# Set-up that begins with the node units on DVE, together with gathered groups of the first phase in bf16 parts

### What is the reference?

```python
h = relu(layernorm(x))                                   # (12500, 96)
for i in range(2):                                       # layer 0, depth 2
    h_self, h_nb = h @ W1[i] + b1[i], h @ W0[i] + b0[i]
    agg = segment_sum(h_nb[src], dst)                    # sum over 200000 edges
    h = concat([h_self, agg]) @ W2[i] + b2[i]
    h = h / std(h, ddof=1)
x = x + h
# then one mean aggregation, three normalized ones with relu between, and
# an edge network: per edge relu([h[src], h[dst]] @ Wm1 + bm1) @ Wm2 + bm2,
# times a mask, summed by dst, and a node network on the sums
```

### Which lines change?

The set-up of DVE is cut into eight functions, which run between the node units instead of ahead of them; only five short operations stay ahead. The loads of x move from SP's queue to ACT's, whose first four are issued at the very start, and the loads of the edge lists move behind those of the weights. `AGG` is cleared by ACT in five pieces instead of by POOL in one. The gathered groups of the first pass are taken from the bf16 parts: each unit stores its parts too, POOL gathers 576 bytes a row instead of 384 into two places instead of four, PE multiplies a bf16 one-hot (as the stationary operand) with 289 columns of parts, DVE sums the three parts, PE turns the sum, and DVE adds it two quads later. `make_group` runs at the third quad of five instead of the first. The two halves of a batch's row numbers are turned one right behind the other, in a bank of the dense blocks. Some work at the end of the first pass is put in another order.

The core of the diff:

```diff
+CLEAR_AT = (0, 6400, 7957, 9514, 11071, N + WIN)
+CONSTANTS = 9 + len(CLEAR_AT) - 1
 PREPARE_AT = {32 * c - 22: c for c in range(1, BATCHES)}
-TURN_BATCH_AT = {-(-(32 * c - 22) // 5) * 5 + 2 + 5 * n: (c, n) for c in range(1, BATCHES) for n in range(2)}
+TURN_BATCH_AT = {32 * c - 18: c for c in range(1, BATCHES)}
...
+        PLACES_0 = GF[:, 0:2 * TPG * PW // 2].bitcast(BF16)
+        GP_0 = [PLACES_0[:, k * TPG * PW:(k + 1) * TPG * PW].rearrange("p (i q) -> p i q", i=TPG) for k in range(2)]
+        WSB_0 = GF[:, TPG * PW:TPG * PW + D + 1]
...
-            for name, dst in (("dst", REL[:, :].bitcast(I32)), ("src", SRC[:, :])):
-                sp.dma_start(dst[:, 0:(GROUPS - 1) * TPG].rearrange("p (g i) -> p g i", i=TPG),
-                             t[name][0:(GROUPS - 1) * GE].rearrange("(g p i) -> p g i", p=P, i=TPG)
-                             ).then_inc(s_edges, 16)
-                sp.dma_start(dst[:, (GROUPS - 1) * TPG:GROUPS * TPG],
-                             t[name][LAST:E].rearrange("(p i) -> p i", i=TPG)).then_inc(s_edges, 16)
             sp.wait_ge(s_const, 4)
             sp.dma_start(dpad[0:1, 2 * P:3 * P], ones[0:1, :].bitcast(I32)).then_inc(s_pad, 16)
+            sp.wait_ge(s_pad, 32)
+            sp.dma_start(t2[T2_BODY:T2_ROWS, 0:P],
+                         bass.AP(dpad.tensor, 0, [[ROW, T2_ROWS - T2_BODY], [1, P]])).then_inc(s_t2, 16)
...
+            for name, dst in (("dst", REL[:, :].bitcast(I32)), ("src", SRC[:, :])):
+                sp.dma_start(dst[:, 0:(GROUPS - 1) * TPG].rearrange("p (g i) -> p g i", i=TPG),
+                             t[name][0:(GROUPS - 1) * GE].rearrange("(g p i) -> p g i", p=P, i=TPG)
+                             ).then_inc(s_edges, 16)
+                sp.dma_start(dst[:, (GROUPS - 1) * TPG:GROUPS * TPG],
+                             t[name][LAST:E].rearrange("(p i) -> p i", i=TPG)).then_inc(s_edges, 16)
...
-            for v in range(UNITS):
-                load_in(v)
...
-            pool.memset(AGG[:, :], 0.0).then_inc(s_const, 1)
-            pool.memset(G[:, :, :, D:D + 1], 1.0).then_inc(s_const, 1)
+            pool.memset(PLACES_0.rearrange("p (k q) -> p k q", q=PW)[:, :, PQ:PW], 1.0).then_inc(s_const, 1)
...
-                if i == 0 and a * GG + g > 1:
+                if i == 0 and a == 0 and g > 1:
+                    pool.wait_ge(f_sum, g + 1)
+                if i == 0 and a:
                     pool.wait_ge(f_sum, a * GG + g - 1)
-                if a == 0:
-                    gather_tile(a, g % PLACE, (DG + g) * TPG + i, i, f_rows[g % PLACE])
-                else:
-                    tile = (DG + g) * TPG + i
-                    pool.indirect_dma_start(GP[g % PLACE][:, i, :], None, part_rows[a % 2],
-                                            bass.IndirectOffsetOnAxis(ap=SRC[:, tile:tile + 1], axis=0)
-                                            ).then_inc(f_rows[g % PLACE], 16)
+                tile = (DG + g) * TPG + i
+                place = GP[g % PLACE][:, i, :] if a else GP_0[g % 2][:, i, 0:PQ]
+                pool.indirect_dma_start(place, None, part_rows[a % 2],
+                                        bass.IndirectOffsetOnAxis(ap=SRC[:, tile:tile + 1], axis=0)
+                                        ).then_inc(f_rows[g % PLACE], 16)
 
             def first_aggregation():
 
-                pool.wait_ge(S["tab"], 16 * done(S, "tab", 0))
+                pool.wait_ge(S["par"], 16 * done(S, "par", 0))
...
+            def load_in(v):
+
+                t0, n, _ = tiles(v % 2, v // 2)
+                if v >= 4:
+                    act.wait_ge(S["xc"], this(S, "xc", 0, v - 4))
+                whole_tiles = min(n, N // P - t0)
+                act.dma_start(u3(XIN[v % 4], whole_tiles), rows_dram(t["x"], t0, whole_tiles)).then_inc(n_in[v % 4], 16)
+                if whole_tiles < n:
+                    act.dma_start(XIN[v % 4][0:N % P, whole_tiles * D:(whole_tiles + 1) * D],
+                                 t["x"][N - N % P:N, :]).then_inc(n_xt, 16)
+
+            for v in range(4):
+                load_in(v)
...
+            def clear_sums(n):
+                c0, c1 = CLEAR_AT[n], CLEAR_AT[n + 1]
+                act.activation(AGG[:, c0:c1], zcol[0:D + 1, 0:1].to_broadcast([D + 1, c1 - c0]), ACT.Copy
+                               ).then_inc(s_const, 1)
+
+            clear_sums(0)
...
+                if phase == 0:
+                    act.dma_start(newparts[0][:, t0 * PQ:(t0 + n) * PQ].rearrange("p (j q) -> p j q", q=PQ),
+                                  PARTS[:, t0 * PW:(t0 + n) * PW].rearrange("p (j q) -> p j q", q=PW)[:, :, 0:PQ]
+                                  ).then_inc(s["par"], 16)
+                    return
...
+                    if v and v + 3 < UNITS:
+                        load_in(v + 3)
                     root(S, 0, v % 2, v // 2)
+                    if 0 < v < len(CLEAR_AT) - 1:
+                        clear_sums(v)
                     store_rows(S, 0, v % 2, v // 2)
+                    if v:
+                        store_parts(S, 0, (v - 1) % 2, (v - 1) // 2)
...
+            node_in()
             act.wait_ge(s_ready, 1)
             n_extra = load(act, ET.Activation, NX[0:1, 0:1], EXTRA)
-            node_in()
...
+            def consts():
+                dve.wait_ge(s_const, 8)
+                link(dve.tensor_copy(IOF[:, :], IOI[:, 0:GROUPS]))
+                link(dve.tensor_copy(IO16[:, :], IOI[:, 0:MW]))
+                link(dve.tensor_copy(PCOL[:, :], IOI[:, MW:MW + 1]))
+                link(dve.tensor_scalar(WL[:, :], IOF[:, 0:BATCHES], float(P), None, ALU.mult))
+                link(dve.tensor_scalar(WL[:, :], WL[:, :], PCOL[:, 0:1], float(WN), ALU.add, ALU.mult))
...
+            def edge_lists():
+                dve.wait_ge(s_edges, 64)
+                link(dve.tensor_copy(REL[:, :], REL[:, :].bitcast(I32)))
+                link(dve.tensor_tensor(REL[:, :].rearrange("p (g i) -> p g i", i=TPG),
+                                       REL[:, :].rearrange("p (g i) -> p g i", i=TPG),
+                                       XTAB[:, 2, :].unsqueeze(2).to_broadcast([P, GROUPS, TPG]), ALU.subtract))
+                link(dve.memset(REL[0:MASKED, (GROUPS - 1) * TPG:GROUPS * TPG], FAR))
+                assert steps[0] == SETUP_DONE
...
+                after = {1: first_rows, 2: starts, 4: lists, 5: lists_out, 6: rows_of_t2, 7: weights, 9: guards,
+                         10: edge_lists}
+                consts()
                 for v in range(UNITS):
+                    if v - 1 in after:
+                        after[v - 1]()
...
-                    if 0 < v <= 6:
-                        row_numbers(v - 1)
+                    if 11 < v <= 17:
+                        row_numbers(v - 12)
                     if v == FIRST_BUILD - 6:
                         prepare(0)
-                    if v == FIRST_BUILD - 4:
-                        turned_batch(0, 0)
-                    if v == FIRST_BUILD - 2:
-                        turned_batch(0, 1)
+                    if v == FIRST_BUILD - 3:
+                        turned_batch(0, PS[:, 3, 0:2 * P])
...
+                def sum_group(g):
+                    dve.wait_ge(f_sum, g + 3)
+                    dve.tensor_reduce(WSB_0[:, 0:D], PS[:, 0, 0:3 * D].rearrange("p (m f) -> p f m", m=3), AX, ALU.add)
+                    dve.tensor_copy(WSB_0[:, D:D + 1], PS[:, 0, 3 * D:3 * D + 1]).then_inc(f_cp, 1)
+
                 def add_group(g):
-                    add(g, 0, g, f_sum, f_acc, rows, first=DG, dense=added["blocks"] + 1)
+                    base = load(dve, ET.DVE, BASE_I[0:1, DG + g:DG + g + 1], N - 1)
+                    dve.wait_ge(f_turn, g + 1)
+                    dve.wait_ge(f_acc, g + 2)
+                    dve.wait_ge(d_add, added["blocks"] + 1)
+                    accumulate(rows, base, PS[0:rows, 0, 3 * P:4 * P]).then_inc(f_acc, 1)
                     added["groups"] += 1
 
                 def make_group(g):
                     if g < GG:
-                        make(g, g % 2, g + 1, f_sum, f_oh, first=DG, places=IOF[:, 0:WIN])
+                        make(g, g % 2, g + 1, f_sum, f_oh, first=DG, places=IOF[:, 0:WIN], tiles_of=OHB)
...
+                        sum_group(q // 5 - 1)
+                    if q % 5 == 2 and q > 5:
                         add_group(q // 5 - 1)
+                    if q % 5 == 3 and q > 5:
                         make_group(q // 5 + 1)
...
+                sum_group(GG - 1)
+                dve.memset(HTS_2[D:D + 1, :], 1.0).then_inc(s_ones, 1)
+                counted()
+                add_block(DB - 1)
                 add_group(GG - 1)
-                dve.memset(HTS_2[D:D + 1, :], 1.0).then_inc(s_ones, 1)
+                dve.wait_ge(b_ev, WINDOWS)
                 can_be_fast()
-                dve.wait_ge(b_ev, WINDOWS)
-                add_block(DB - 1)
                 link(dve.tensor_copy(PLACES, IOF[:, 0:WIN]))
                 last_units(S, 1)
...
```

(164 more changed lines are left out.)

97 lines of the change are left out of this document (19 added, 78 removed).

### What did one profiled run look like?

One profiled execution on the slowest core, in us unless ns is written; L12 is line 12 of the kernel. 1 busy time (PEld: TensorE's weight loads), 2 busy tenths in 40 slices (PEclk: granted clock), 3 DMA queues, 4 the chain that ended last, 5 costly groups with the idle time before them and its releaser, 6 DMA issues.

```text
span 8145.3 us, 154644 instructions
## 1 busy us (share of the span) xinstructions
PE 6968.5 (86%) x53277; PEld 5505.7 (68%) x53277; DVE 3575.0 (44%) x8557; ACT 1559.0 (19%) x3105; POOL 5678.2 (70%) x5834
## 2 busy tenths in 40 slices
PE   1899999899998999899998999899996777777777
PEld 0667667677776777677776777677775666666665
DVE  7777777434443333322222322233334444444443
ACT  2666666311110000000000000000001111111111
POOL 1766666477776777677776777677775777777776
PEclk9999999999999999999999999999998999999999
DMA  5323323466666666666666666666664454454544
GB/s 99 109 99 106 105 99 106 151 178 182 181 182 191 184 182 186 194 169 173 172 172 190 172 171 172 191 179 185 183 183 123 142 146 143 144 145 142 146 140 125
DMA packets 756688, 1270.83 MB, mean 156 GB/s; under 512 B 285540, under 2 KB 583591, under 8 KB 749351
## 3 DMA queue, kind: packets, MB, share of 16 engines
q1 hardware_dynamic: 487846, 784.51, 31.2%
q0 software_dynamic: 186464, 374.32, 18.3%
q10 hardware_dynamic: 82082, 108.39, 3.8%
HBM read 1079.51 MB, written 194.22 MB: 156 GB/s over the span
## 4 chain that ended last, share of the span: by engine, by line
POOL 51%; PE 19%; issue 19%; DVE 7%; DMA 2%; ACT 1%; SPq 1%; ACTq 0%; DVEq 0%; POOLq 0%
POOL GF L709 18%; POOL GF L720 17%; POOL work L720 16%; PE PS L2192 6%; PE PS L2304 6%; PE PS L2242 3%; PE PS L2263 2%; DVE FREE L1624 2%; DVE FREE L1626 1%; DMA xres<-work 1%; PE PS L2174 1%; PE PS L2061 1%; DVE work L1632 1%; DMA newparts<-FREE 0%; PE PS L2042 0%
## 5 line engine op out<-in xcount | busy, mean ns | idle before, releaser
L2192 PE MATMUL PS<-PARTS,work 128*128 128x288 bf16 x26950 | 3482.0, 288 | 60.4 <-issue 35.4
L2192 PEld LDWEIGHTS PS<-PARTS,work 128*128 128x128 fp8e4 x26950 | 2656.7, 99 | 716.0 <-issue 63.7
L709 POOL DMA_INDIRECT GF<-table,SRC x2272 | 2286.8, 1007 | 1118.1 <-issue 673.5
L720 POOL DMA_INDIRECT GF<-newparts,SRC x1760 | 1668.4, 948 | 716.9 <-issue 559.9
L720 POOL DMA_INDIRECT work<-newparts,SRC x1760 | 1683.4, 956 | 536.5 <-issue 536.5
L2304 PE MATMUL PS<-PARTS,work 128*128 128x289 bf16 x5390 | 973.1, 291 | 0.0
L1017 ACT ACTIVATE work<-PS 128x396 fp8e4<-128x396 f32 x1760 | 843.7, 500 | 415.5 <-PE PS L2242 374.8
L1705 DVE TENSOR_REDUCE FREE<-PS 128x96 f32<-128x288 f32 x440 | 201.4, 458 | 1482.9 <-PE PS L2174 1465.5
L1632 DVE TENSOR_TENSOR work<-PS,REL 128x1024 bf16<-128x1024 f32 (+1 forms) x636 | 771.7, 1214 | 0.5 <-issue 0.3
L2242 PE MATMUL PS<-FREE 128*128 128x396 bf16 x1760 | 595.0, 340 | 154.9 <-DVE FREE L1626 118.9
L1888 DVE TENSOR_TENSOR work<-work,PS 128x1024 f32<-128x1024 int32 x196 | 393.0, 2005 | 752.2 <-PE PS L2124 747.9
(11 more groups left out here) (268 smaller groups left out, 5472.2 us busy)
## 6 DMA issues: line engine op xcount, KB each, us to landing
work<-amat SPq DMA_DIRECT2D x1925, 224.0 KB
work<-in_dst_dram SPq DMA_DIRECT2D x196, 512.0 KB
amat<-work SPq DMA_DIRECT2D x55, 1568.0 KB, 5.5
work<-in_edge_attr_dram SPq DMA_DIRECT2D x196, 384.0 KB
GF<-table,SRC POOLq DMA_INDIRECT x2272
PARTS<-newparts SPq DMA_DIRECT2D x35, 1008.0 KB, 8.6
GF<-newparts,SRC POOLq DMA_INDIRECT x1760
work<-newparts,SRC POOLq DMA_INDIRECT x1760
```

The source lines that it names most:

```text
L709: pool.indirect_dma_start(G[:, k, i, 0:D], None, table_rows[a % 2], bass.IndirectOffsetOnAxis(ap=SRC[:, tile:tile + 1], axis=0)).then_inc( ...
L720: pool.indirect_dma_start(GP[g % PLACE][:, i, :], None, part_rows[a % 2], bass.IndirectOffsetOnAxis(ap=SRC[:, tile:tile + 1], axis=0)).the ...
L2192: last = pe.matmul(PS[:, DENSE_B[b], 0:PQ], AB[m][:, jj * WIN:(jj + 1) * WIN].bitcast(FP8), PARTS[:, j * PQ:j * PQ + PQ], start=(j == 0), ...
```

### How fast was the old version?

| what | value |
|---|---|
| median of three runs | 8148.81 us |
| profiled execution, its own time | 8147.21 us |
| its span | 8145.3 us |
| mean granted clock of TensorE, as a share of full speed | 0.976 |
| PE busy | 6968.5 us (86%) |
| POOL busy | 5678.2 us (70%) |
| DVE busy | 3575.0 us (44%) |
| ACT busy | 1559.0 us (19%) |
| share of the waiting chain that ends last | POOL 51%, PE 19%, issue 19%, DVE 7% |

### Did it help?

Run time went down by 1.2%.

The changed kernel takes 8046.71 us (median of six, 8044.14 to 8052.84), the kernel before 8145.48 us in the same comparison (median of six). The ratio is 0.988 with a 95% interval of 0.9867 to 0.9893, so about 98 us are gained, with 8062 us forecast in a range of 8015 to 8115. Each trace is of one execution: the profiled execution of the changed kernel took 8055.4 us at a span of 8053.8 us.

The account below looks back on a forecast made before the run. The prediction took DVE to bound the set-up and mostly PE the first pass. From 8149 us it took 42 us for the set-up and 45 us for the first pass, giving about 8062 us, range 8015 to 8115.

Parts of the forecast that it names:

- 42 us for the set-up: Set-up before the first pass: woven with node units, DVE loses its edge-list wait and slow cast, some 38 us, plus short waits.
- 45 us for the first pass: First pass: 42 us from cheaper gathered groups on PE, and waits that shrink a little, counted together as 45 us.
- The gathered groups cost PE less: First pass, PE: products 1.0 us instead of 1.75, a turn adds about 0.27, so 0.5 us saved times 88 groups, 42 us.
- DVE's added work on the groups would not be felt: First pass: DVE gains 0.6 us a group, 53 us in all, yet waits should shrink a little rather than grow.
- DVE now comes to its next quad without the add and the large one-hot in between, so these waits should shrink a little: First pass: DVE's 97 us wait for gathered sums and PE's 75 us for one-hots, per 1000 us, shrink a little.
- units would fill short waits: Set-up: node units woven in fill DVE's short waits, a few us more beyond some 38 us.
- ACT has room: Set-up: stores of the parts and the clearing of AGG can go to ACT, which has room; no separate size given.
- The strongest way to the other side: DVE paces quad pairing, its 53 us come whole, late x voids the set-up gain: about 8200 us; slower had chance 0.03.

### Why the total was right and both of its terms were not

The forecast of 8062 us, faster with 0.93, was borne out by 8046.7 us against 8145.5 us. It was the sum of two terms, 42 us for the set-up and 45 us for the first pass; the traces show 27 us and 69 us, so two errors of about 15 and 24 us stood against each other. That the total came so near is in part luck.

The main cause of the gain is threefold, and the runs take it apart. With only the add of a gathered group moved two quads later and the large one-hot three quads later, in the kernel before with its f32 groups and its old set-up (batches turned in a dense bank, which alone moved nothing), the first pass went from 1323.0 to 1292.2 us and the time to 0.9964 of before. Taking the bf16 groups out of the changed kernel lengthened the pass from 1256.2 to 1294.5 us, so they are worth 38 us; the two together are the whole 69 us of the pass. The set-up brought 27 us: the first dense product came at 184.4 us instead of 211.3 us.

- **The gathered groups cost PE less (forecast 42 us in all for PE): right in mechanism, counted too small.** Eight bf16 products of 289 columns took 1.00 us against 1.75 us of sixteen f32 passes, as counted from the rate of the dense products. But the turn of a group was counted with the length of its row, 0.27 us, where the next product starts 0.11 us after it; the same sum had taken sixteen such passes as 1.75 us, which is 0.11 us each. With 0.11 us the saving is 0.64 us a group, 56 us. PE's busy time fell by 52 us against the same kernel with f32 groups, and that kernel lost 5 us less to the lower clock.
- **DVE's added work on the groups would not be felt (part of the forecast's 3 us of smaller waits): wrong for that part.** With the bf16 groups PE's idle time was 14 us more than with f32 groups (98.9 against 85.2 us), so the groups' net gain was 38 us. Apart from one wait of 2.1 us at most PE waited for one-hots in both kernels, so DVE's sum of the parts is the likely cause; no run shows it by itself.
- **"DVE now comes to its next quad without the add and the large one-hot in between, so these waits should shrink a little": the step that was mis-sized.** It was the right mechanism, counted at 3 us net, and measured at 31 us. In the kernel before, a wait for a block's products (3.61 us), the block's sum, the add and a one-hot of 1.22 us could fall one behind the other; PE, for which DVE is two quads ahead at most, then stood 2.22 us and built at the lower clock behind it (0.51 to 0.54 us a window instead of 0.33). With the two moved apart PE had 23 us less idle time and 8 us less busy time. Undoing only the one-hot's place in the changed kernel took 22.6 us of the pass back. The forecast read the sum of PE's waits (75 us in 1000) as an amount that could only shrink a little; it should have read which instructions stand between two quads of one-hots.
- **The set-up (forecast 42 us): both named costs went, and 11 us of new waits came.** The cast fell from 10.73 to 0.26 us and the 27.8 us for the edge lists vanished, as forecast. DVE's busy time up to the first dense product fell by 10.4 us (157.6 to 147.1), but its idle time only by 16.4 us (53.7 to 37.3), and not by 27.8 us and a few more: DVE waited 2.9 us for x, 3.6 us for the first square, 3.1 us at the write of the second unit's rows without a releaser that the profile names, and 3.4 us for stores of rows to land. The step that failed is that units would fill short waits: none was in flight yet to do it, which is argued and not tried. That "ACT has room" failed by little: with the clearing back on POOL the wait for the first square was still 2.0 us, so ACT's clearing accounts for 1.6 us of it, while the cast was at 10.71 us again and the first dense product came 8.2 us later.
- **The strongest way to the other side (DVE paces the quads and its 53 us come whole on the path, about 8200 us) didn't come about.** DVE's busy share rose in the pass from 0.76 to 0.83 (1011.0 of 1325.6 us, 1044.5 of 1256.2 us), and it still waited for PE's products at 72 of the 88 groups, 60 us in all.

Other parts of the change did nothing that could be measured: with the second node unit two quads earlier again the pass took 1255.3 us against 1256.2 us, with f32 groups and the new places it took 1294.5 us with the rest of the change and 1292.2 us without it, and with the two-step turn of batches replaced alone in the kernel before the ratio was 1.0006.

What stays open is the rest of the set-up's idle time instruction by instruction, and how much of the 8 us less busy time behind the new places is the clock. The granted clock in stretches of 10 us, as (1 - clock) x 10 us added up, accounts for it in size (24 us lost with the old places and 14 us with the new), but no run held the waits and changed the clock alone. Which of the two moves brings what in the kernel with f32 groups wasn't tried. Behind the first pass single executions differ by up to 35 us in code that all kernels share, and that isn't explained.

### What carries over to other kernels?

Where one engine feeds another with little lead, look at what stands between two deliveries in the feeder's program and spread it: two small moves in program order brought 31 us here, and products that cost 1.00 us instead of 1.75 us brought 38 us. A long wait and a long instruction in the same turn cost the consumer more than their sum suggests if its clock falls behind the gap. And when work is moved to the front to overlap, list what the other engines do before the first piece, since nothing is in flight yet that could hide it.

### What did the hardware show?

DVE's cast of 196 columns takes 0.26 us in the changed kernel and 10.7 us when it starts 0.1 us after a POOL memset of 12628 columns, which takes 10.62 us; this was so in the kernel before (10.73 us) and came back when the memset alone was put back (10.71 us). The Trainium skill, "SBUF — State Buffer", section "SBUF: two separate sides", says that DVE and GpSimd (POOL) share a pair of ports as an exclusive lock: the one that starts first has it for the whole instruction, and a DVE instruction in a mode that uses two ports is then fully blocked. The traces agree, as the cast ends 0.2 us after the memset in both; that the cast runs in such a mode no trace shows.

TensorE's granted clock fell to the lower of its two levels (1.2 GHz) behind many, not all, of the waits of 2.2 us and more in the first pass: from 450 to 460 us of the kernel before it is 0.83 on average, with the wait of 2.22 us that ended at 454.88 us in it, while the changed kernel has a wait of 2.38 us that ended at 410.15 us, and from 410 to 420 us its clock is 1.00. Eighteen stretches of 10 us were below 0.97 in the pass before, seven after.

An f32 pass of 128 columns has a row of 0.27 us, but in a series of them each comes 0.11 us after the one before (sixteen in 1.75 us), and one between bf16 products delays the next by 0.11 us.
